# A graph attention network: the order of subtractions and sum matmuls in TensorE's program

**Trace summary.** How to read it: one execution, slowest core, us unless ns; L and a number is a source line. 1 busy time by engine, 2 the same in 40 slices (tenths; PEclk the granted TensorE clock), 3 DMA queues, 4 the chain that set the end, 5 groups by cost and what they waited for, 6 DMA issues and landing times.

```text
span 2585.9 us, 44683 instructions
## 1 busy us (share of the span) xinstructions
PE 2143.8 (83%) x16033; PEld 1889.5 (73%) x16033; DVE 2078.1 (80%) x3287; ACT 2000.1 (77%) x2794; POOL 339.0 (13%) x703
## 2 busy tenths in 40 slices
PE   0677774888989889898988989889889988988997
PEld 0444443778878788887877888788878878878885
DVE  1799997998788779978887888788789879968642
ACT  0599983778878778887887788788778878877984
POOL 0100000111112011111211111121112121111100
PEclk9999996989999999999999999999999999999997
DMA  4000000000000000000000000000000000000000
GB/s 139 9 0 0 0 1 1 1 1 1 2 1 1 1 2 1 1 1 2 1 1 2 1 1 1 2 1 1 2 1 1 1 2 1 1 1 9 11 21 16
DMA packets 19300, 15.94 MB, mean 6 GB/s; under 512 B 3763, under 2 KB 18712, under 8 KB 19032
## 3 DMA queue, kind: packets, MB, share of 16 engines
q1 hardware_dynamic: 13354, 11.21, 1.5%
q10 hardware_dynamic: 5662, 1.87, 0.3%
q0 software_dynamic: 96, 0.32, 0.0%
HBM read 11.56 MB, written 6.00 MB: 7 GB/s over the span
## 4 chain that ended last, share of the span: by engine, by line
PE 35%; issue 20%; DVE 16%; ACT 7%; POOL 6%; DVEq 0%; POOLq 0%; ACTq 0%
PE psum L1984 23%; DVE ring L1830 8%; DVE largest L1806 6%; PE psum L1965 6%; ACT psum L2148 3%; PE psum L1898 2%; ACT ring L2155 2%; PE psum L1883 1%; PE psum L1935 1%; DVE peak L1814 1%; POOL node_major L1715 1%; PE psum L1944 1%; POOL dst_cols L1752 1%; POOL dst_cols L1742 1%; ACT drop_row L2127 1%
## 5 line engine op out<-in xcount | busy, mean ns | idle before, releaser
L1984 PE MATMUL psum<-hidden,ring 125*125 125x129 f32 x11250 | 1534.3, 284 | 33.0 <-ACT held_sums L2172 27.4
L1984 PEld LDWEIGHTS psum<-hidden,ring 125*125 125x125 f32 x11250 | 1379.3, 194 | 109.9 <-issue 45.5
L1830 DVE SCALAR_TENSOR_TENSOR ring<-psum,counts 125x625 f32<-125x625 f32 x1125 | 867.1, 804 | 386.6 <-PE psum L1965 382.8
L2148 ACT ACTIVATE psum<-drop_row,al_drop 125x625 f32<-125x625 f32 x1125 | 849.2, 784 | 369.5 <-DVE ring L1830 366.4
L1806 DVE SCALAR_TENSOR_TENSOR largest<-counts,al_tiny,largest 125x625 f32<-125x625 int8 (+1 forms) x752 | 870.8, 1159 | 8.6
L2155 ACT ACTIVATE ring<-ring 125x1250 f32<-125x1250 f32 x563 | 694.7, 1234 | 0.9 <-DVE ring L1830 0.8
L1965 PE MATMUL psum<-dst_rows,src_rows 125*125 125x512 bf16 x2250 | 497.6, 303 | 50.8 <-ACT psum L2148 49.2
L1965 PEld LDWEIGHTS psum<-dst_rows,src_rows 125*125 125x125 bf16 x2250 | 273.3, 138 | 72.7 <-ACT psum L2148 60.1
L424 PE MATMUL psum<-code_hot,lane_hot 128*125 128x500 bf16 x628 | 198.6, 440 | 67.7 <-DVE code_hot L368 67.7
L424 PEld LDWEIGHTS psum<-code_hot,lane_hot 128*125 128x125 bf16 x628 | 120.5, 192 | 145.5 <-DVE code_hot L368 112.9
L461 ACT ACTIVATE counts<-sums 125x500 int16 (+2 forms) x157 | 169.7, 1081 | 17.6
(11 more groups left out here) (161 smaller groups left out, 1091.9 us busy)
## 6 DMA issues: line engine op xcount, KB each, us to landing
windows_d<-packed_d SPq DMA_DIRECT2D x1, 4084.0 KB
hidden<-in_x ACTq DMA_DIRECT2D x5, 312.5 KB
hidden<-in_x SPq DMA_DIRECT2D x5, 312.5 KB
out<-hidden SPq DMA_DIRECT2D x5, 312.5 KB
all_firsts<-firsts_d SPq DMA_DIRECT2D x1, 664.1 KB
weights<-in_L_gnn_conv_W SPq DMA_DIRECT2D x1, 576.0 KB, 7.9
att<-in_L_gnn_conv_att_src SPq DMA_DIRECT2D x1, 576.0 KB, 9.5
att<-in_L_gnn_conv_att_dst SPq DMA_DIRECT2D x1, 576.0 KB, 11.5
```

Source lines behind the costliest of these rows:

```text
L1830: nc.vector.scalar_tensor_tensor(out=ring[0:LANES, n % RING, :], in0=bent(n), scalar=0.0, in1=counts[:, t, chunk_columns(c)], op0=ALU.min, ...
L1984: last = nc.tensor.matmul(sums(i), ring[0:LANES, n % RING, LANES * i:LANES * (i + 1)], hidden[0:LANES, l % 2, t, :], start=first and i % 3 ...
L2148: nc.scalar.activation(bent(n), drop_row[:, G % ROWS_KEPT, :], ACT.Relu, bias=al_drop[:, l % 2, t, 0:1]).then_inc(bent_ready, 1)
```

**Old kernel.**

| what | value |
|---|---|
| median of 3 runs | 2586.43 us (2583.18 to 2589.31) |
| profiled execution, its own time | 2587.72 us |
| its span | 2585.9 us |
| TensorE matmuls busy | 2143.8 us (83%) |
| VectorE busy | 2078.1 us (80%) |
| ScalarE busy | 2000.1 us (77%) |
| GpSimd busy | 339.0 us (13%) |
| mean granted TensorE clock | 0.959 of full speed |

**Reference program.**

```python
h = x @ W
e = leaky_relu((h @ a_src)[src] + (h @ a_dst)[dst], 0.2)
m = segment_max(e, dst)
ex = exp(e - m[dst])
alpha = ex / (segment_sum(ex, dst)[dst] + 1e-16)
x = relu(segment_sum(alpha[:, None] * h[src], dst) + b)
```

**Patch.** In TensorE's program, before, a pair of tiles n and n+1 went: subtraction of n, the first product of tile n-4, subtraction of n+1, and then the remaining four products of tile n-4 and five of n-3. After, it goes: subtraction of n, all five products of tile n-4, subtraction of n+1, all five of n-3. The pieces of other work (turns, the next layer's dense steps) stay where they were, behind the subtraction of their slot. The other engines' programs are the same.

```diff
@@ -2044,7 +2044,6 @@
                 turn_columns(0, 0)
                 spread_row(0, 0)
                 parts = {}
-                adding = iter(())
                 for pair in PAIRS:
                     for n in pair:
                         l, slot = divmod(n, SLOTS)
@@ -2069,10 +2068,7 @@
                                 turn_columns(k, g)
                             if slot == turned + 6:
                                 spread_row(k, g)
-                        if n == pair[0]:
-                            adding = add_tiles([m - LAG for m in pair if m >= LAG])
-                            next(adding, None)
-                    run(adding)
+                        run(add_tiles([n - LAG] if n >= LAG else []))
                 run(add_tiles(range(PAIRS[-1][0] - LAG + len(PAIRS[-1]), LAYERS * SLOTS)))
                 run(finish_decoder(CHUNKS - 1))
```

**Forecast.** No engine alone was taken as the limit; it passes between TensorE and VectorE. From 2586.4 us, 18 for passages plus 4 for turned columns less 2 at group ends gave 2606 us, range 2578 to 2642.

**Effect.** Change in run time: +3.3%.

The changed kernel takes 2669.18 us (2667.2 to 2678.24, 4 runs) and the kernel before 2586.05 us (2583.18 to 2589.31, 4 runs). The ratio is 1.0328, 95% interval 1.0301 to 1.0355: slower by 83 us. The profiled execution is the longest of the four, 2678.24 us, with a span of 2676.5 us at a mean granted clock of 0.954. The other three took 2667.2 to 2670.2 us at 0.958 to 0.960, and the profile before had 0.959; so a different mean clock is not where the 83 us come from.

The account below looks back on a forecast made before the run.

Parts of the forecast that it names:

- the place of the loss: Between VectorE's two masks of a pair: a wait there, then maxima, ScalarE's second bend and the exponential start later.
- the second mask would wait for the second subtraction: In pairs TensorE leads, VectorE waits some 0.8 to 0.9 us between masks; second subtraction about 1.5 us after the first.
- in most pairs the new wait would be taken out of the old one: VectorE already waited for the subtraction 315 times, 1.2 us a time; in most of those pairs this covers the new wait.
- some 30 passages of the limit from TensorE to VectorE: 3 to 4 passages in each of 9 layers, when VectorE enters heavy maxima later; about 30 at 0.6 us, 18 us.
- all pairs with a handover would cost alike: Each passage of the limit from TensorE to VectorE was priced at 0.6 us, with a loss of up to 0.9 us.
- VectorE's later column work: Makes TensorE wait longer for the turned columns, at 39 waits totalling 79.0 us; 0.1 us each adds 4 us.
- an earlier end of a group's last tile: The forecast said the first tile's sums end about 0.45 us earlier, giving back 2 us at group ends.
- ScalarE's late second bend: In pairs TensorE leads, ScalarE's second bend starts some 0.8 to 0.9 us later; no separate cost given.

**Why the prediction was wrong.**

The direction was forecast (slower, chance 0.70) and the place of the loss too, but the time was put at 2606 us with a range to 2642, and it is 2669.18 us: a loss of 83 us where 20 were expected.

**The main cause.** TensorE's order puts a whole tile's ten sum matmuls between the two subtractions of a pair, and VectorE's program still masks both tiles of the pair (adds the counts to them, each mask behind the subtraction of its tile) before it does any of the running maxima that it owes the next groups. So VectorE stands still between its two masks. Its idle time before second masks rose from 63 to 308 us; 170 us of that was taken out of its idle time before first masks, and 75 us stayed, of 90.6 us by which the profiled executions differ. With the masks put in turn with the maxima as well, TensorE's order being that of the change, the kernel took 2598.3 us, 1.0039 times the time of before (1.0025 to 1.0053): all but some 10 of the 83 us were gone. The granted clock was also higher there (0.966 to 0.968, against 0.958 to 0.960 in three of the changed kernel's four runs), for which some 20 us can be set at most (an estimate, 0.8% of the time). With VectorE's order changed and TensorE's left as it was, it took 2640.3 us (1.0209). Each of the two changes alone is slow, and both together are nearly as fast as neither.

**That the second mask would wait for the second subtraction, 0.8 to 0.9 us in pairs that TensorE leads.** Right, in kind and in size. The 308 us before second masks are spread over 333 pairs, 0.9 us each in the mean; a plain pair has 0.61 us. The second subtraction starts 1.48 us after the first in the median, for which about 1.5 us was forecast.

**That in most pairs the new wait would be taken out of the old one, and only some 30 passages of the limit from TensorE to VectorE would cost 0.6 us each, 18 us.** This is the step that failed. The absorption is real but smaller: 170 of 245 us, and 75 us stayed where 18 were expected. The estimate counted passages and took the old waits, 1.2 us on average, as slack in most pairs. They were not all lying where the new ones arose: VectorE waited for subtractions 315 times before and 418 times after. A delay of half the size, three products ahead of the second subtraction instead of five, already cost 37 us (2625.4 us), so the cost went nearly in proportion to the shift and little of it was free behind the first mask; up to some 10 of these 37 us may be a clock lower by 0.4%.

**That all pairs with a handover would cost alike.** The pairs were taken at one price, and they differ much. Layers 2, 4 and 6 grew by 18 us each, layers 1, 3, 5 and 7 by 2 to 5.6 us. In even layers TensorE's turns of the maxima (its transposes of them) at the even slots, a slot being a tile's place in its layer, share the half of the pair that now also holds the ten sum matmuls. That this is the reason was tried at one slot only: the changed order in the single pair at slot 24 of the five even layers cost 13 us (2602.0 us), and taking it back there alone in the changed kernel returned 11 us (2658.2 us; 15 us by the ratios to the kernel before). What makes up the rest of the even layers' growth is open.

**That VectorE's later column work would cost TensorE 0.1 us in each wait for the turned columns, 4 us.** The term is not there in the total: TensorE's wait for these columns did not grow (79.0 us before, 77.9 after). The mechanism does show in one place. At slot 28 a wait of 1.18 us arose where there had been none, behind the late mask of slot 25: delay in that mask, in the row reduction behind it, in GpSimd's column operations and in the turn adds up in one chain. In the changed kernel, layer 4:

```profile
1461.82 0.78 PE L1935 MATMUL psum<-ident,largest 125*125 125x125 f32 x5 [2.57 <-ACT drop_row L2123]
...
1462.44 2.09 PE L1984 MATMUL psum<-hidden,ring 125*125 125x129 f32 x10
...
1465.17 0.81 DVE L1830 SCALAR_TENSOR_TENSOR ring<-psum,counts 125x625 f32<-125x625 f32 x1 [4.30 <-PE psum L1965]
...
1471.91 0.50 PE L1944 MATMUL psum<-ident_b,dst_cols 125*125 125x125 bf16 x5 [1.18 <-POOL dst_cols L1752]
```

The mask waited 4.30 us (2.48 us before). Here a stretch at the lower level of TensorE's clock makes it worse: behind a wait of 2.57 us for ScalarE's row the granted clock was 1.2 GHz, and the ten sum matmuls ahead of the second subtraction took 2.09 us instead of 1.32. The kernel before waited 2.02 us there and had such a stretch too, but behind the second subtraction. The wait alone does not settle the level: with slot 24 alone changed, after a wait of 2.02 us the clock stayed at 2.4 GHz in layer 4, ten matmuls took 1.26 us, and the wait of 1.18 us for the columns arose all the same. The Trainium skill, page "TensorE: Matmul & The Clock Gate", section "What's actually happening", says that a gate passes all or half of the clock by how busy the array has lately been; the profile agrees in that only these two levels, 1.2 and 2.4 GHz, appear.

**That an earlier end of a group's last tile would give back 2 us.** This gain was not seen by itself. With the changed order only in pairs in which a group starts, layers 3 and 5 became 4.5 and 1.2 us shorter, layers 2, 4 and 6 became 7.9 us longer, and the kernel 29 us slower (2617.8 us). Layer 3 also became 3.0 us shorter with only slot 24 of the even layers changed, so a shorter odd layer does not show this gain. TensorE's wait for the held sums rose with the change, from 27.4 to 44.0 us. It rose further, to 61.8 us, in the kernel with both orders in turn, which lost only 10 us; so it is at most a small part of the 83 us. Whether it is those 10 us was not tried.

**That the clock or ScalarE's late second bend might be the cause instead.** Three of the four runs had a mean granted clock of 0.958 to 0.960, as before (0.959), and were slower by 81 us or more. The second bend starts 0.86 us after the first in the median of the changed kernel, and 1.35 us after it in the kernel with both orders in turn, which is nearly as fast as before.

**What to carry to other kernels.**

The order of one engine's program is a contract with the in-order programs of its partners. If a producer's items are moved apart, look at what the consumer has placed behind the second of them, and move that in between in the same change; either change alone lost 2 to 3% here, both together 0.4%. Do not take an engine's average wait as slack for a new wait: find the pairs in which the two fall together, and price apart those in which other chained work shares the slot, since five pairs of 563 carried about a sixth of the loss (9 to 18 of 83 us).

**What the runs showed of the hardware.**

GpSimd's small column operations (125x10 elements) were short or long, and which of the two went with the instruction that VectorE had begun last. Counted from 600 us on in the changed kernel, of 261 that began under one of VectorE's masks, which read PSUM and SBUF, none took over 0.5 us, and their median was 0.23 us. Of 51 that began under a part of the running maxima (the instructions that read the counts and the old maxima, both in SBUF), all took over 0.5 us, and the median was 0.85 us. In the kernel before it was none of 256 and 42 of 42. So a change of VectorE's timing also changes which of GpSimd's operations are slow: of those that TensorE awaits at slot 28 of layer 4, two went from 0.21 and 0.23 us to 0.85 us each. The Trainium skill, page "GPSIMD Engine Reference", section "Key points", says that GpSimd shares its SBUF interfaces with VectorE and that the two contend while VectorE reads two SBUF inputs; these counts agree with it.
